# One two-operand compare per one-hot field in place of eight compares with a scalar

**Profile.** One profiled execution on the slowest core, in us unless ns is written; L12 is line 12 of the kernel. 1 busy time (PEld: TensorE's weight loads), 2 busy tenths in 40 slices (PEclk: granted clock), 3 DMA queues, 4 the chain that ended last, 5 costly groups with the idle time before them and its releaser, 6 DMA issues. The chain is left out here.

```text
span 427.0 us, 8018 instructions
## 1 busy us (share of the span) xinstructions
PE 358.9 (84%) x2794; PEld 339.0 (79%) x2794; DVE 252.3 (59%) x713; ACT 149.3 (35%) x314; POOL 291.7 (68%) x313
## 2 busy tenths in 40 slices
PE   0616468878999889999999999999988987999967
PEld 0416458878998879899999998899778986999855
DVE  3356658839683577656856685677566582543420
ACT  1022233343342334254425442544243332344322
POOL 6777406777777777777777777777777777777330
PEclk9967779989999999999999999999999998899979
DMA  4444833252524533253325432543244325222110
GB/s 82 154 151 152 218 121 76 69 117 75 99 56 85 119 69 88 70 109 80 89 71 113 86 76 68 114 83 78 73 103 84 82 62 102 73 59 56 21 19 0
DMA packets 30665, 37.39 MB, mean 88 GB/s; under 512 B 9699, under 2 KB 24332, under 8 KB 30642
## 3 DMA queue, kind: packets, MB, share of 16 engines
q0 software_dynamic: 10240, 19.74, 22.5%
q1 hardware_dynamic: 20402, 17.35, 14.0%
HBM read 33.96 MB, written 0.01 MB: 80 GB/s over the span
## 5 line engine op out<-in xcount | busy, mean ns | idle before, releaser
L343 POOL DMA_INDIRECT rows<-in_table,ids_now x298 | 283.9, 953 | 108.7 <-issue 89.6
L670 DVE TENSOR_SCALAR onehot<-ids_all,row_number 125x256 fp32r<-125x256 int32 x472 | 146.7, 383 | 23.3 <-DMA ids_all<-in_ids_t 23.1
L386 PE MATMUL layer<-onehot,table_hi 125*128 125x256 f32 x472 | 124.0, 300 | 16.1 <-ACT fieldsT L545 10.6
L402 PE MATMUL gram_ps<-fieldsT 128*122 128x104 f32 x1024 | 120.9, 273 | 7.5 <-DVE gram L728 4.6
L402 PEld LDWEIGHTS gram_ps<-fieldsT 128*122 128x122 f32 x1024 | 116.7, 191 | 12.1 <-issue 6.2
L386 PE MATMUL layer<-onehot,table_lo 125*128 125x256 f32 x472 | 119.8, 291 | 0.0
L386 PEld LDWEIGHTS layer<-onehot,table_hi 125*128 125x128 f32 x472 | 94.6, 200 | 19.2 <-ACT fieldsT L545 12.9
L386 PEld LDWEIGHTS layer<-onehot,table_lo 125*128 125x128 f32 x472 | 94.7, 201 | 0.0
L728 DVE COPY gram<-gram_ps 26x208 f32<-26x208 f32 x120 | 43.5, 363 | 67.8 <-DMA pairs<-gram 32.9
L371 PE MATMUL turned<-ident,rows 128*128 128x128 f32 x298 | 51.7, 286 | 36.4 <-DMA rows<-in_table,ids_now 22.7
L575 ACT ACTIVATE gram<-gram_ps 26x208 f32<-26x208 f32 x120 | 40.6, 338 | 90.4 <-PE gram_ps L402 58.6
(11 more groups left out here) (40 smaller groups left out, 182.4 us busy)
## 6 DMA issues: line engine op xcount, KB each, us to landing
ids_all<-in_ids_t SPq DMA_DIRECT2D x59, 125.0 KB
rows<-in_table,ids_now POOLq DMA_INDIRECT x298, 3.0
gram<-in_table SPq DMA_DIRECT2D x8, 500.0 KB
denseT<-in_dense SPq DMA_DIRECT2D x8, 128.0 KB, 6.7
h<-in_w SPq DMA_DIRECT2D x3, 256.0 KB, 16.8
pairs<-gram SPq DMA_DIRECT2D x15, 39.0 KB
w_sb<-in_w SPq DMA_DIRECT2D x1, 512.0 KB, 6.7
pairs<-gram SPq DMA_DIRECT2D x14, 34.5 KB
```

What stands on the lines that cost most here:

```text
L343: eng.indirect_dma_start(rows[:, h, f, :], None, gather_tables[f], bass.IndirectOffsetOnAxis(ap=ids_now[:, h, f:f + 1], axis=0))\
L386: mm = eng.matmul(layer_ps[bank_of(n, f)][:, 0:BS], part[:, f, c, :], onehot[:, f % OR, c, :], start=(c == 0 and part is table_hi), stop=( ...
L402: mm = eng.matmul(gram_ps[m % 2][0:GM, g, 0:QUADS * NI], left, right, start=True, stop=True)
L670: mm = eng.tensor_scalar(onehot[:, f % OR, c, :], ids_all[:, f % HALF, :], row_number[0:VP, c:c + 1], None, ALU.is_equal)
```

**Timings so far.**

| | before |
|---|---|
| time, median of 2 | 431.21 us |
| span of the profiled execution | 427.0 us |
| TensorE matmul (PE) busy | 358.9 us, 84% |
| VectorE (DVE) busy | 252.3 us, 59% |
| ScalarE (ACT) busy | 149.3 us, 35% |
| GpSimd (POOL) busy | 291.7 us, 68% |
| compares, L670, 472 of 125x256 | 146.7 us |
| gathers, L343, 298 | 283.9 us |
| TensorE waited for gathered rows | 22.7 us |
| TensorE waited for one-hot tiles | 5.4 us |

**Task.**

```python
e = jnp.stack([tbl_0[ids[:, 0]], tbl_1[ids[:, 1]], ..., tbl_25[ids[:, 25]]], axis=1)
T = jnp.concatenate([r_dense[:, None, :], e], axis=1)      # 2048 x 27 x 128
Z = jnp.einsum('bnd,bmd->bnm', T, T)
z = Z[:, iu0, iu1]                                         # pairs above the diagonal
h = jnp.concatenate([z, r_dense], axis=1)
h = jnp.maximum(h @ W_top1 + b_top1, 0.0)                  # 479 -> 512
h = jnp.maximum(h @ W_top2 + b_top2, 0.0)                  # 512 -> 256
y = h @ W_top3                                             # 256 -> 1
```

**Patch.** The eight `tensor_scalar` compares of a field, each of 125 x 256 indices with one row number per partition, become one `tensor_tensor` compare of 125 x 2048 elements. Its first input is the field's indices, repeated 8 times by a step of 0; its second is the row numbers, each repeated 256 times by a step of 0. Output, waits and the semaphore that is raised at the end are the same.

```diff
-                    for c in range(OC):
-                        mm = eng.tensor_scalar(onehot[:, f % OR, c, :], ids_all[:, f % HALF, :],
-                                               row_number[0:VP, c:c + 1], None, ALU.is_equal)
-                    mm.then_inc(onehot_ready, counts(n, f))
+                    eng.tensor_tensor(onehot[:, f % OR, :, :],
+                                      ids_all[:, f % HALF, :].unsqueeze(1).broadcast_to([VP, OC, BS]),
+                                      row_number[0:VP, :].unsqueeze(2).broadcast_to([VP, OC, BS]), ALU.is_equal)\
+                       .then_inc(onehot_ready, counts(n, f))
```

**Estimate beforehand.** The prediction took GpSimd's serial gathers to bound the kernel: 51 fields x 1.4 us of hold = 71 us, added to 431 gives 502 us, less a little for holds in waits: 500 us, range 480 to 520 us.

**Effect.** Run time went up by 17.1%.

With the change the kernel takes 504.8 us (median of 2 runs, 502.7 and 506.9), against 431.21 us before: a ratio of 1.171, 95% interval 1.164 to 1.179. It is 17% slower.

A forecast was written before the change was run, and what follows sets the result against it.

The forecast's parts named there:

- What paces the kernel: GpSimd's 298 gathers, 1.24 us each one after another, last starting at 393.1 us; 14 us freed on VectorE worth almost nothing.
- The length of the new compare: VectorE's merged two-input compare of 2048 elements: 1225 ns plus 1024 x 1.04, so 2.29 us against 2.52 us a field.
- The hold of one compare: Gather on GpSimd blocked until about the end of the two-input compare running beside it: say 1.4 us per compare.
- 1.05 us back to back: Lower hold of a gather, for compares following each other at once: 2.29 - 1.24 us.
- 1.67 us at random phase: Upper, average hold if a gather's start falls anywhere relative to the compare: 2.29 - 0.62 us.
- What the idle time absorbs: Holds of the first eight fields mostly fall into GpSimd's 18.8 us of idle, leaving 51 fields on the chain.
- The sum: 51 fields x 1.4 = 71 us on the gathers' chain; 431 + 71 = 502 us, less a little: 500 us.
- holds that fall in waits: Small deduction for holds of gathers absorbed by waits, taking the forecast from 502 to 500 us.
- The route by which it would not have been slower: Row numbers fetched outside the contended path, gathers keep 1.24 us, time about 430 us; chance of within 2%: 0.06.

The follow-up runs named there:

- the doubled compare: Against the kernel before: one compare per field of 125x2048 elements, one wide input and one scalar per partition, taking 1.29 us; 468.84 us, ratio 1.090.

**Why the prediction was right.**

The kernel became 74 us slower because the compare now reads two wide inputs from SBUF in one instruction of 2.28 us, and a GpSimd gather that comes during it is held until it ends. The gathers took 368.1 us in place of 283.9, and they are the stream that paces the kernel. With the compare replaced by one of the same length (2.33 us) that has one wide input and does not run at the doubled rate, the kernel took 429.79 us beside 430.67 us for the kernel before: without the second input the length costs nothing. With two inputs in eight pieces of 0.42 us it took 444.29 us, 14.3 us more than before: the second input alone costs that much, and the long instruction makes 74 us of it. By the Trainium skill, page "SBUF — State Buffer", section "Who interferes with whom", a VectorE instruction with two SBUF inputs contends with a GpSimd one that reads SBUF, and one with a single input, outside the modes that double its rate through both of its ports, does not; both halves agree, with +84.2 us and +0.1 us in the gathers.

Point by point:

- What paces the kernel. The forecast was that the gathers do, back to back to 393 us, and that VectorE's time is worth almost nothing. Right: VectorE's compares fell by 13.0 us (146.7 to 133.7; 14 had been forecast), and the time followed the last gather, +74.6 us, to within 1 us.
- The length of the new compare, 2.29 us by two rows of other two-input instructions. It measured 2.28 us.
- The hold of one compare, 1.4 us as a guess between 1.05 us back to back and 1.67 us at random phase. It measured 84.2 / 59 = 1.43 us. That the mean fits so well is in part luck, as 1.4 was picked between the two and two parts inside it were off, in opposite directions. First, a hold is about 0.12 us shorter than the compare's remaining time, since the gather runs that long before it is stopped: a gather that started 2.08 us before a compare's end took 1.95 us more than 0.94. The subtract in the profile before had shown this already, with 0.54 us left and 0.42 us of hold. Second, the forecast let a gather in between any two compares in direct succession. After the change 15 compares directly follow another; at 11 of these a gather got in between the two, and the next was held by the second compare for 0.94 to 1.04 us; at the other four a gather stayed held through both, for 3.2 to 4.6 us. For one, the gather that starts at 205.28 us lasts 4.44 us, to 0.82 us after the end of a pair of compares that runs from 204.40 to 208.90 us.
- What the idle time absorbs. The forecast left the first eight fields out, 8 x 1.4 = 11 us. GpSimd's wait for indices shrank by 9.9 us, nearly all of it in one wait that ends at about 66 us.
- The sum. The forecast took 51 fields x 1.4 = 71 us on the chain and then 2 us off "for holds that fall in waits". Measured: 84.2 - 9.9 = 74.3 us, and nothing more was absorbed. These two, 3 and 2 us, make up the difference between 500 and 504.8 us to within the 4 us by which the two runs differ.
- The route by which it would not have been slower: broadcast row numbers fetched outside the contended path. It did not happen; a repeated value from SBUF, one per 256 elements, held the gathers until the instruction's end, and did so too when the two-input compare was cut into eight pieces of 0.42 us: that kernel took 444.29 us, with 19.9 us more in the gathers.

What the forecast had not seen is why the old form was harmless. It read from the profile that gathers beside the scalar compares keep 0.94 us, and named the second input alone as what holds them. But one scalar compare over the whole field, 1.29 us long, as if at two elements at a time, held the gathers for 41.9 us in all, and the kernel took 468.84 us. In the kernel before, the eight pieces of 0.34 us leave the gathers at 953 ns in the mean. Had the change kept one wide input and only merged the pieces, that reasoning would have said "no change", and would have been wrong by 9%.

**What to carry to other kernels.**

Where GpSimd issues gathers back to back, price a VectorE instruction by what it does to them, not by its own time: an instruction of 2.28 us with two wide SBUF inputs, or one of 1.29 us with one at the doubled rate, held a gather until it ended, so merging short instructions into long ones can lose far more than it saves (13 us won on VectorE, 74 us lost). Look in the profile for an instruction whose median stands still while its maximum grows, and then for a constant interval between its end and the end of another engine's work. A test that keeps the length and takes away the second input, and one that keeps the second input and takes away the length, tell the two apart.

**What the runs showed of the hardware.**

- A gather of 128 rows (0.944 us on GpSimd, 0.30 us to the next) can be held at two points. A two-input instruction or a doubled one, which takes half the time per element, holds it with 0.82 us of its work left (54 gathers after the change, 27 with the doubled compare); a doubled one also holds it with 0.12 us left. After the change no long gather ended 0.12 us behind a two-input compare; with the doubled one-input compare 29 did.
- From 0.94 us in all, these points lie 0.12 and 0.82 us after a gather's start, as an estimate. The recorded starts fit only roughly. After the change, six gathers that started between 0.09 us before and 0.01 us after a compare's start were not held, and one that started 0.05 us after it took 3.05 us. With the doubled compare, five gathers that it joined 0.63 to 0.71 us after their start kept 0.94 to 0.95 us.
- The longest gather after the change, 5.51 us, started 0.18 us before the first of its two compares, when by that estimate it should have been past the first point. VectorE was running a copy from SBUF to SBUF (438.81 to 439.26 us) when this gather started at 438.87 us. Whether the copy held it until the compares took over was not tested.
- The second point bears on a rule of the Trainium skill, page "SBUF — State Buffer", section "Who interferes with whom": whichever of a two-port VectorE instruction and a GpSimd one comes first keeps the shared pair and the other blocks. In the kernel with the doubled compare, the compare at 173.11 us came after the start of its gather at 172.78 us and still held it for 0.79 us. Here the measurement decides: coming first did not keep the gather from being held, and what counts is more likely the moment at which it needs the port.
- Whether a one-input compare from SBUF doubles its rate hung on its shape: 8 x 256 elements took 1.28 us, 11 x 186 elements, written as one run of 2046, 2.33 us. The Trainium skill, page "VectorE: DVE Perf Modes", section "What auto-detection actually checks", ties the doubling to outermost counts of source and destination that are both even or equal; the two times agree.
- The short scalar compares of the kernel before seem to be doubled as well: from 343 ns for 256 elements to 1282 ns for 2048, the medians, is 0.52 ns per element, where two-input instructions take 1.04. They hardly hold the gathers, whose mean is 953 ns, but seem to be held: by their records, 94 of the 472 pieces started 0.5 to 0.6 us after the start of a gather, and these took 540 ns in the mean, against 343 ns for the median piece. So the loss lands on VectorE, which has time to spare here. Why no gather waits for the remainder of such a piece was not tested.
